# Two graph layers in one block: the passage between them reordered, and the three parts of h made without GpSimd

### Which function is being tuned?

```python
a = (adj == 1)
# layer 0
h = relu(layernorm(x))
x = x + a @ h + h
# layer 1
h = relu(layernorm(x))
wh = h @ weight_w
e = leaky_relu((wh @ a_src)[:, None] + (wh @ a_dst)[None, :], 0.01)
attention = softmax(where(adj > 0, e, -1e9), axis=1)
x = x + attention @ wh + bias
```

### What does the change do?

In the start, GpSimd's two subtractions for half 0 of h (the rest and part 2) move to VectorE, and the casts of ScalarE stand between other comparisons; the third comparison is cut into its two quarters. At the passage, the spreading of edges of chunk 3 stands before `take_wh`, `copy_s` before the sum of the means, and the eighth half chunk is multiplied in three pieces, with the mean's product between them. The second block is gone: each engine's layer 1 program stands in a function (`later_...`) called at the end of the first block, behind a wait for the flag; its body is the old one, but for SyncE, which issues both x1 loads before the partial sums and waits for the stores of those itself.

```diff
-        def multiply1(pe, s, par, h, lo):
+        def multiply1(pe, s, par, h, lo, ks=range(HC)):
 
             v, slot = order(s, par, h // 2, lo)
-            wait_apart(pe, masks_ready, done(v * 2 + h % 2 + 1))
-            for k in range(HC):
+            if ks[0] == 0:
+                wait_apart(pe, masks_ready, done(v * 2 + h % 2 + 1))
+            for k in ks:
...
-            if h % 2 == 1:
+            if h % 2 == 1 and ks[-1] == HC - 1:
                 last.then_inc(chunk_done, 1)
...
+        def later_sync(sp):
+            sp.wait_ge(flag_ready, 1)
+            general = sp.value_load(flag[0:1, 0:1], min_val=0, max_val=1)
+            with sp.If(general == 0):
...
+                for par in range(2):
+                    load_x1(par, par)
+                for b in range(2):
+                    sp.wait_ge(pair_stored[b], 2 * NE * 16 + 16)
+                for par in range(2):
+                    load_partial(par, par)
...
+        def later_vector(dve):
+            dve.wait_ge(flag_ready, 1)
+            general = dve.value_load(flag[0:1, 0:1], min_val=0, max_val=1)
+            with dve.If(general == 0):
...
@@ sync @@
+                sp.wait_ge(multiplied, done(2 * T))
                 sp.wait_ge(x1_stored, 16 * NS)
                 sp.wait_ge(wh_stored, 16 * NS + 16)
                 sp.wait_ge(s_stored, 16 * NS + 16)
+                later_sync(sp)
@@ vector @@
                 clamp(0, 0)
-                for stage, k in ((2, 0), (1, 1), (2, 1)):
+                for stage, k in ((2, 0), (1, 1), (3, 0), (2, 1), (4, 0), (3, 1)):
                     norm_early(stage, k)
...
                         if first(turn):
-                            if r < 2:
-                                norm_early((3, 4)[r], 1)
+                            if r == 0:
+                                norm_early(4, 1)
...
                 split(dve, 0, 0, 5, 1)
+                edges_of(dve, 0, 0, 3, 1)
                 take_wh(NS - 1)
...
                 dve.sem_inc(d_abs_ready, 1)
-                edges_of(dve, 0, 0, 3, 1)
                 split(dve, 0, 0, 6, 1)
                 split(dve, 0, 0, 7, 1)
+                copy_s(NS - 1)
                 dve.wait_ge(g_built, done(NS))
...
                 dve.sem_inc(mean_sum_ready, 1)
-                copy_s(NS - 1)
...
-                nc.vector.tensor_scalar(flag[:, :], d_abs[:, 1:2], SAFE, None, ALU.is_gt)
+                nc.vector.tensor_scalar(flag[:, :], d_abs[:, 1:2], SAFE, None, ALU.is_gt).then_inc(flag_ready, 1)
                 split(dve, 1, 1, 3, 1)
                 chunk(dve, 1, 1, 2, 1)
+                later_vector(dve)
@@ tensor @@
                 multiply1(pe, 0, 0, 6, 1)
+                multiply1(pe, 0, 0, 7, 1, range(0, HC // 2))
                 pe.wait_ge(g_built, done(NS))
-                multiply1(pe, 0, 0, 7, 1)
+                multiply1(pe, 0, 0, 7, 1, range(HC // 2, HC - 2))
                 pe.wait_ge(s_copied, done(NS))
                 pe.wait_ge(mean_sum_ready, 1)
                 nc.tensor.matmul(psum[:, 6, 0:D], ones[:, :], square[:, 0, :], start=True, stop=True
                                  ).then_inc(mean_ready, 1)
+                multiply1(pe, 0, 0, 7, 1, range(HC - 2, HC))
                 pe.wait_ge(mean_taken, 1)
                 for h in range(2, 4):
                     multiply1(pe, 1, 1, h, 1)
+                later_tensor(pe)
@@ scalar @@
                 def norm_early(stage, k):
                     parts = h_parts[:, k * HALF:(k + 1) * HALF]
-                    if stage == 3 and k == 0:
-                        act.wait_ge(rest_ready, 1)
-                    else:
-                        act.wait_ge(ln_v[k], stage + 1)
+                    act.wait_ge(ln_v[k], stage + 1)
...
-                def compare(r):
+                def compare(r, qs=(0, 1)):
 
                     act.wait_ge(packed, done(r + 1 - 2))
-                    for q in range(2):
+                    for q in qs:
...
                 compare(1)
                 norm_early(2, 0)
                 evacuate(0, 0)
+                norm_early(1, 1)
                 compare(2)
+                norm_early(3, 0)
                 evacuate(0, 1)
-                norm_early(1, 1)
-                norm_early(3, 0)
-                compare(3)
+                norm_early(2, 1)
+                compare(3, (0,))
                 evacuate(0, 2)
-                norm_early(2, 1)
+                norm_early(3, 1)
+                compare(3, (1,))
+                compare(4)
                 evacuate(0, 3)
-                compare(4)
-                norm_early(3, 1)
                 compare(5)
@@ gpsimd @@
-                early_parts = h_parts[:, 0:HALF]
-                pool.wait_ge(ln_a[0], 3)
-                nc.gpsimd.tensor_tensor(sq_all[0], h_all[:, 0], early_parts[:, :, 0, :], ALU.subtract
-                                        ).then_inc(rest_ready, 1)
-                pool.wait_ge(ln_a[0], 4)
-                nc.gpsimd.tensor_tensor(early_parts[:, :, 2, :], sq_all[0], early_parts[:, :, 1, :], ALU.subtract
-                                        ).then_inc(h_ready[0], 1)
...
-        with nc.Block() as block:
-            @block.sync
-            def _(sp):
-                general = sp.value_load(flag[0:1, 0:1], min_val=0, max_val=1)
-                with sp.If(general == 0):
...
+                later_gpsimd(pool)
```

More of the change, by code:

```diff
@@ L223, in gnn_two_layers @@
         ln_v, ln_a = [sem("ln_v0"), sem("ln_v1")], [sem("ln_a0"), sem("ln_a1")]
-        ln_mean, rest_ready = sem("ln_mean"), sem("rest_ready")
+        ln_mean = sem("ln_mean")
         h_ready = [sem("h_ready0"), sem("h_ready1")]
@@ L303, in gnn_two_layers @@
         signs_ready, low_ready, masks_ready = sem("signs_ready"), sem("low_ready"), sem("masks_ready")
-        block_done = sem("block_done")
+        block_done, flag_ready = sem("block_done"), sem("flag_ready")
         chunk_done, sums_ready = sem("chunk_done"), sem("sums_ready")
@@ L427, in multiply_last, with lo_of, superblocks @@
                 last.then_inc(block_done, 1)
+        fin = sb("fin", [P, SUP, 3], F32)
+        PAIRS1, PAIRS0 = (NE - 2) // 2, (NE + 1) // 2
+        def lo_of(s):
+            return int(s < NE)
+        def superblocks(eng, body):
+            with eng.Fori(0, PAIRS1) as pair:
+                for par in range(2):
+                    body(pair * 2 + par, par, 1, 1, 1)
+            for s in range(2 * PAIRS1, 2 * PAIRS0):
+                body(s, s % 2, lo_of(s), lo_of(s + 1), lo_of(s + 2))
+            with eng.Fori(PAIRS0, NS // 2 - 1) as pair:
+                for par in range(2):
+                    body(pair * 2 + par, par, 0, 0, 0)
+            body(NS - 2, 0, 0, 0, None)
@@ new lines, in settle, with load_x1, load_partial, rows @@
+        def settle(eng):
+            eng.wait_ge(signs_ready, done(12))
+            eng.wait_ge(masks_ready, done(10))
+            eng.wait_ge(chunk_done, done(4))
+        def later_sync(sp):
+            sp.wait_ge(flag_ready, 1)
+            general = sp.value_load(flag[0:1, 0:1], min_val=0, max_val=1)
+            with sp.If(general == 0):
+                def load_x1(s, par):
+                    sp.dma_start(x1_back[:, par], x1_sups[s]).then_inc(x1_in[par], 16)
+                def load_partial(s, par):
+                    sp.dma_start(partial_back[:, par].rearrange("p n c d -> p (n c d)"), partial_dram[s]).then_inc(partial_in[par], 16)
+                def rows(s, par, lo, more=True, partial=False):
+                    if more:
+                        v, _ = order(s, par, NCH - 1, lo)
+                        sp.wait_ge(signs_ready, done(v * 2 + 2))
+                        load_s(sp, s + 2, par)
+                    sp.wait_ge(rows_out, done(s + 1))
+                    sp.dma_start(out_rows[s], x1_back[:, par]).then_inc(out_done, 16)
+                    if partial:
+                        load_partial(s + 2, par)
+                    if more:
+                        sp.wait_ge(out_done, s * 16 + 16)
+                        load_x1(s + 2, par)
+                for par in range(2):
+                    load_x1(par, par)
+                for b in range(2):
+                    sp.wait_ge(pair_stored[b], 2 * NE * 16 + 16)
+                for par in range(2):
+                    load_partial(par, par)
+                with sp.Fori(0, PAIRS1) as pair:
+                    for par in range(2):
+                        rows(pair * 2 + par, par, 1, partial=True)
+                for s in range(2 * PAIRS1, 2 * PAIRS0):
+                    rows(s, s % 2, lo_of(s), partial=lo_of(s + 2))
+                with sp.Fori(PAIRS0, NS // 2 - 1) as pair:
+                    for par in range(2):
+                        rows(pair * 2 + par, par, 0)
+                rows(NS - 2, 0, 0, more=False)
+                for b in range(SUP):
+                    sp.wait_ge(rows_out, done(NS + b))
```

(85 more changed lines are left out.)

364 lines of the change are left out of this document (125 added, 239 removed).

### What does the profiler show before the change?

The page is one execution under the profiler, slowest core; times in us unless marked ns, Lnnn a source line. Parts: engine busy times, 40 slices in busy tenths (PEclk is TensorE's granted clock), DMA queues, the critical chain, the costliest instruction groups (busy, mean ns, idle before and its releaser), DMA issues. The chain is left out here.

```text
span 1330.4 us, 42949 instructions
## 1 busy us (share of the span) xinstructions
PE 1218.7 (92%) x16749; PEld 1194.7 (90%) x16749; DVE 1100.9 (83%) x2264; ACT 913.0 (69%) x1942; POOL 189.0 (14%) x139
## 2 busy tenths in 40 slices
PE   0778778899999999999999989999999999999997
PEld 0777768899999999999999889999999999999997
DVE  7778887999989999999998659888888877677766
ACT  5534233557565756575657979999888888998880
POOL 3101110221022202220220511111111110000000
PEclk9899999899999999999999989999999999999999
DMA  9899999999999999999994011111111110000000
GB/s 352 296 419 414 420 421 419 381 406 410 410 395 409 417 407 410 412 420 410 407 410 176 6 65 42 41 40 40 40 40 40 47 39 18 14 18 17 10 2 10
DMA packets 61706, 304.20 MB, mean 229 GB/s; under 512 B 7536, under 2 KB 25392, under 8 KB 28848
## 3 DMA queue, kind: packets, MB, share of 16 engines
q1 hardware_dynamic: 47888, 287.73, 53.9%
q10 hardware_dynamic: 13728, 15.19, 3.2%
HBM read 287.76 MB, written 15.14 MB: 228 GB/s over the span
## 5 line engine op out<-in xcount | busy, mean ns | idle before, releaser
L405 PE MATMUL psum<-gparts,arena 128*128 128x195 bf16 x6656 | 574.2, 248 | 12.5 <-DVE arena L389 6.8
L405 PEld LDWEIGHTS psum<-gparts,arena 128*128 128x128 fp8e4 x6656 | 572.0, 97 | 14.4 <-issue 13.5
L749 PE MATMUL psum<-arena 128*128 128x192 bf16 x4096 | 371.7, 251 | 11.2 <-DVE arena L522 7.6
L749 PEld LDWEIGHTS psum<-arena 128*128 128x128 fp8e4 x4096 | 346.8, 100 | 14.8 <-issue 12.5
L509 DVE TENSOR_SCALAR arena<-arena 128x2048 fp8e4<-128x2048 int32 x246 | 309.0, 1277 | 42.5 <-DMA arena<-adj 39.3
L354 ACT ACTIVATE arena<-arena,sd 128x512 int8<-128x512 f32 x432 | 267.6, 707 | 32.1 <-DVE arena L386 23.4
L354 ACT ACTIVATE pair_sign<-arena,sd 128x512 int8<-128x512 f32 x416 | 257.5, 707 | 16.3 <-DVE arena L386 16.3
L904 ACT ACTIVATE arena<-psum 128x512 uint16<-128x512 f32 x128 | 77.1, 603 | 226.4 <-PE psum L732 226.3
L732 PEld LDWEIGHTS psum<-pack,arena 128*128 128x128 fp8e4 x4096 | 116.2, 97 | 86.7 <-issue 86.1
L732 PE MATMUL psum<-pack,arena 128*128 128x16 bf16 x4096 | 121.3, 169 | 74.6 <-DVE arena L509 60.3
L362 DVE TENSOR_SCALAR arena<-words 128x512 uint16<-128x512 uint16 (+1 forms) x424 | 97.4, 302 | 92.9 <-PE psum L405 88.3
(11 more groups left out here) (137 smaller groups left out, 841.1 us busy)
## 6 DMA issues: line engine op xcount, KB each, us to landing
arena<-adj SPq DMA_DIRECT2D x256, 1024.0 KB, 8.3
partial_sums<-gparts ACTq DMA_DIRECT2D x44, 195.0 KB, 7.0
arena<-partial_sums SPq DMA_DIRECT2D x11, 780.0 KB, 4.5
arena<-s_row SPq DMA_DIRECT2D x16, 256.0 KB, 3.6
wh_rows<-arena ACTq DMA_DIRECT2D x16, 130.0 KB, 8.5
gparts<-x SPq DMA_DIRECT2D x2, 1024.0 KB, 8.2
arena<-x ACTq DMA_DIRECT2D x16, 128.0 KB, 11.1
x_rows<-arena ACTq DMA_DIRECT2D x16, 128.0 KB, 9.0
```

The source lines that it names most:

```text
L405: last = nc.tensor.matmul(psum[:, 4 * par + b, g * 3 * DE:(g + 1) * 3 * DE], m[:, slot, (h % 2) * HC + k, b * P:(b + 1) * P].bitcast(FP8), ...
L749: last = nc.tensor.matmul(psum[:, bank, 0:3 * D], m8[:, t, :], h_parts[:, tt, :, :].rearrange("p c d -> p (c d)"), start=False, stop=(tt = ...
```

### How long did it take before?

| | |
|---|---|
| time, median of 3 runs | 1339.76 us (1335.71 to 1341.36) |
| the profiled execution | 1332.14 us, its span 1330.4 us |
| TensorE busy | 1218.7 us, 92% of the span |
| VectorE, ScalarE, GpSimd busy | 1100.9, 913.0, 189.0 us |
| chain that ended last | TensorE line 405: 38% |

### What did the forecast say?

It took the adjacency stream's DMA to bound 74 to 725 us and TensorE to bound from 812 us, with losses between paid in full. Start 4.5 plus passage 10.8 made 15.3 us; 1339.8 less this is 1324.5, range 1318 to 1331.

### What happened to the run time?

New time over old: 0.9879, so faster.

The changed kernel takes 1321.83 us (median of 4 runs, 1317.39 to 1322.65) against 1337.74 us for the kernel before (median of 4 runs, 1331.92 to 1341.36). The ratio is 0.9879, with a 95% interval of 0.9855 to 0.9904: faster by 1.2%, or 16 us. The two profiled executions have spans of 1315.6 and 1330.4 us, 14.8 us apart. In the page before, TensorE was busy for 1218.7 us, VectorE for 1100.9, ScalarE for 913.0 and GpSimd for 189.0.

The account below looks back on a forecast made before the run.

Parts of the forecast that it names:

- The block's end: TensorE's waits of 5.37 us at 781.91 and 2.52 us at 808.59, plus slow products: 3.9 + 2.5 + 1.0 us saved.
- The flag and the branch: In the joined block, loading the flag and branching would keep about 1.5 us of TensorE's 5.37 us wait.
- the slow products: TensorE's 256 products in 24.16 us took 2 us more than at the later pace; half may go, 1.0 us.
- the last wait: TensorE's 2.52 us at 808.59, behind VectorE, would go because GpSimd can start near 765 us; 2.5 us saved.
- The order of the passage: Between the stream and layer 1's products, TensorE's waits of 3.01 and 0.41 us would go: 3.0 + 0.4 us.
- The wait for the edges: TensorE's 3.01 us at 752.10, behind one spreading of edges, would go by moving it into an idle stretch; 3.0 us.
- The wait for the mean: TensorE's wait of 0.41 us for the mean in the passage would go; 0.4 us saved.
- The start: Ahead of the adjacency stream: cast at about 37, h complete at about 41.5, clamp at about 53; net 4.5 us saved.
- the split comparison: In the start, splitting the third comparison would delay some loads; counted within the net 4.5 us.
- the two subtractions: In the start, GpSimd's two subtractions go and two passes of 2.3 us come to VectorE.

### Why was the prediction right in its sum, and which steps missed?

The prediction said 1324.5 us from 1339.8, a gain of 15.3; measured were 1321.83 us, a ratio of 0.9879 (0.9855 to 0.9904), that is 16 us by the medians, and 14.8 us between the two profiled spans. The range was 1318 to 1331 us.

**The main cause is the end of the first block, which is gone.** With the second block alone put back, the kernel took 1.0002 (0.9981 to 1.0023) times the time of the kernel before: the gain was gone. In the kernel before, at the block's end all engines waited for ScalarE, which finished its signs last, at 780.11 us. TensorE stood for 5.37 us there. GpSimd and the loads it needs began anew, so that its first addition came at 794.18 us, VectorE waited 6.08 us for it and TensorE another 2.52 us behind VectorE. After the change the flag is ready at 761 us, SyncE issues the loads at 762 to 764 us, GpSimd adds at 775.29 us, and TensorE's products run on: from its first product behind the mean to the first of superblock 2 it needs 33.58 us instead of 43.16.

**The block's end, predicted 7.4 us, was worth 9.58 between these two products.** The prediction sized it as TensorE's waits of 5.37 and 2.52 us, less 1.5 for loading the flag and branching, plus 1 us of the 2 that the next products were slow. Two terms missed. The flag and the branch cost TensorE nothing in the changed kernel: 384 products ran through in 33.00 us. (Where TensorE was made to wait for ScalarE's last sign in front of them, 1.47 us passed from that sign to its next product.) And the slow products were TensorE's clock: behind the stop the granted clock was 0.50 (1.2 GHz), and from 788 us on it was 1.00 again (2.4 GHz), as the windows of the kernel before show (busy us of TensorE, weight loads, VectorE, ScalarE, GpSimd, then granted clock, DMA share, GB/s):

```profile
782.00:785.00 3.00, 3.00 (x20) 2.78 (x20) 2.81 (x9) 0.27 (x1) 0.00 (x0) 0.50 0.86 266
785.00:788.00 3.00, 3.00 (x30) 2.91 (x28) 2.93 (x4) 0.00 (x0) 0.00 (x0) 0.77 0.99 388
788.00:792.00 4.00, 4.00 (x50) 4.00 (x48) 2.54 (x3) 2.29 (x4) 0.00 (x0) 1.00 0.13 46
```

20 products ran in the first 3 us, 50 in the last 4. Without the stop it stays at 1.00, and all 2.2 us are saved (256 products took 24.16 us, and at the pace of 384 in 33.00 they take 22.0), not half. What was overrated: a wait of 0.57 us for VectorE stays. The terms 5.37 + 2.52 + 2.2 - 0.57 give 9.5.

**Adding TensorE's waits was sound here, but it hides the structure.** With GpSimd alone held until ScalarE's signs were done, the time from TensorE's first product of layer 1 behind the loop of layer 0 to the end grew by 9.8 us; with TensorE alone held, by 10.8; with the whole block put back, by 13 to 15. The two limits run side by side. An estimate from these three numbers is that removing either one alone would have brought only 2.4 to 5 us, by which the whole exceeds the other; no kernel tried it. The prediction expected the last wait to go because GpSimd could start near 765 us. Its first addition came 10 us later, at 775.29 us, which was still early enough. That GpSimd could be the costlier path of the two was in none of its terms: it stood there only as the 2.52 us of TensorE's last wait. With the whole block put back, the chain of work that ended last runs over the load of the partial sums, GpSimd and VectorE to TensorE's first product of superblock 2.

**The order of the passage, predicted 3.4 us, saved 2.99 us ahead of the mean and is worth 2.1 in the end.** The prediction added the two waits of 3.01 and 0.41 us. The wait for the edges fell from 3.01 to 0.34 us. The wait for the mean, which the prediction took off whole, grew from 0.41 to 1.71 us. In both kernels VectorE takes the mean behind a spreading and a split. Before, these ended at 761.55 us, and VectorE waited 3.51 us for the mean's product at 764.66; now the product comes at 756.75, and VectorE is the late one, until 759.8. What made up for it is a term that the prediction had at nothing, TensorE's clock, which fell behind the wait of 3.01 us too. The first stretch is from the kernel before, the second from the changed one (columns as above):

```profile
752.00:756.00 4.00, 3.90 (x27) 3.64 (x28) 2.86 (x2) 4.00 (x7) 3.64 (x4) 0.57 0.00 0
```

```profile
747.00:751.00 4.00, 3.83 (x45) 3.86 (x46) 1.58 (x2) 4.00 (x7) 3.48 (x6) 1.00 0.00 0
```

27 products were under way in those 4 us where the changed kernel has 45. From the first of these 128 products to the mean's product behind them the kernel before needed 12.56 us; at the changed kernel's pace, 112 in 9.58, they need 10.95, so the clock cost 1.6 us. 2.67 - 1.30 + 1.6 gives the 3.0 us. With the old order in the joined block the same slow products are back (128 in 12.73 us), and the time to the end was 2.06 us longer. With the new order and two blocks nothing of it was left: TensorE reached the end earlier and waited 9.19 us there instead of 5.37. The gain of the order exists only because the block was joined.

**The start, predicted 4.5 us, came out smaller.** The times of its chain came out: cast at 37 us predicted and 36.88 measured, h complete at 41.5 and 41.11, the clamp at 53 and 53.68. One link was another than the prediction had. It let TensorE's second product wait for h; in the changed kernel no product waits for h. What TensorE waits for, 9.24 us until 40.83, is the second quarter of the third comparison, and the clamp comes 12.85 us behind that. With the subtractions back on GpSimd it was the same comparison, TensorE's packing behind it came at 46.19 us, and the clamp 12.72 us later. So cutting and delaying that comparison, which the prediction had only as a delay of some loads, is what the clamp follows in both traces. What failed in the sum is the step from the clamp to the end, which took nearly all of the clamp's gain, with next to nothing off for the split comparison. That comparison opens a hole in the stream at 38 to 46 us (DMA share 0.82 instead of 0.95); by 80 us 3.1 us are left, and at TensorE's first product of layer 1 behind the loop the traces show 1.4 to 2.3 us. Whether the last us are lost in the stream or in the scatter of single executions stays open: with the old start the kernel took 0.9918 (0.9889 to 0.9947) of before, 0.9879 with the new one, and these intervals overlap.

**Why the subtractions had to leave GpSimd.** The prediction priced the two subtractions by their durations, 2.3 us each on VectorE. What they do to VectorE weighs more: beside GpSimd's subtraction a 128x32 operation of VectorE took 3.88 us (3.89 in the kernel before), without it 0.18. With the subtractions back on GpSimd and the casts in the new order, the clamp came at 58.91 us, later than in the kernel before (57.67). The Trainium skill, page "SBUF — State Buffer", section "SBUF: two separate sides", says that GpSimd's operations and those of VectorE that use two ports, or take two inputs from SBUF, contend for one shared pair of ports, which one holds for its whole instruction while the other blocks. The trace with the subtractions back on GpSimd agrees, since the small operation ended (30.07 us) as the subtraction did (30.04).

**The errors partly cancelled.** Of 15.3 us, start and order were 2.7 us too high by the trace (4.5 + 3.4 against 2.26 + 2.99), the block's end 2.2 us too low (7.4 against 9.58). That the sum came so near to the 14.8 us of the traces is luck to this extent. With only one of the two put right the forecast would have been 1327.2 or 1322.3 us, still inside the range.

### What carries over to other kernels?

A barrier between two stages costs what the slowest engine at it costs, and then the restart: loads, the lag of a slow engine, TensorE's clock. Look for the engine that arrives last and for the one that starts last, which need not be the one whose wait is in the list; and expect that work saved on the others ahead of a barrier is given back at it.

Before moving small work to GpSimd to spare VectorE, look in the trace at VectorE's operations beside it: an operation that should take 0.2 us and takes 3.9 tells what the help costs.

### What did the runs show of the hardware that had not been expected?

Every stop of TensorE of about 3 us or more in the passage was followed by a stretch at half clock: those of 3.01 and 5.37 us in the kernel before, of 2.99 us with the old order in one block, of 9.19 us with two blocks, and of 8.68 and 8.87 us with one engine held. By the pace of 384 products in 33.00 us these stretches cost 1.6 to 2.4 us each. With TensorE alone held until ScalarE's signs were done, 8.87 us of rest were followed by a granted clock of 0.50 and 0.76 and cost 2.4 us more. With GpSimd alone held so, the same happened behind TensorE's wait of 8.68 us, as the windows of that kernel show:

```profile
801.40:805.00 3.60, 3.58 (x23) 3.35 (x24) 3.57 (x5) 3.60 (x7) 2.36 (x2) 0.51 0.17 57
805.00:809.00 4.00, 4.00 (x50) 4.00 (x48) 3.86 (x7) 4.00 (x8) 1.71 (x2) 1.00 0.00 0
```

23 products ran in 3.6 us at a clock of 0.51, and 50 in the next 4 us at 1.00. The wait of 2.52 us at 808.59 in the kernel before was not followed by it, nor was one of 2.31 us with two blocks. The Trainium skill, page "TensorE: Matmul & The Clock Gate", section "What's actually happening", says that the clock has just two levels, 1.2 GHz for an idle array and 2.4 GHz for a busy one; the granted clocks of 0.51 and 1.00 in these rows agree, and values such as 0.57 and 0.77 above are means over stretches that hold both levels.

GpSimd's first addition behind its all-reduce came late each time: 7.8 us after its data had landed in the kernel before, 8.7 us after its release where it was held, with nothing in the profile that it waited for. Its later additions show no such lag. What it does in that time was not tried.
